# Two message products in one matmul instruction, and a gather loop whose jump back carries no hint

## The chip, the cores and the metric

The kernel runs on one core of one Trainium2 chip. The core has five instruction streams that run beside each other and wait for each other through semaphores: PE (TensorE, matrix products, with PEld for its weight loads), DVE (VectorE), ACT (ScalarE), POOL (GpSimd, which here also issues the gathers) and SP (SyncE, which issues plain transfers). The metric is the device time of one execution in microseconds (us); lower is better.

## The reference, cut to what matters

A graph of 3125 nodes with 256 features, 53,125 edges of 8 types, and behind it a feed-forward layer with 16 experts of which each node uses two.

```python
xn  = layernorm(x)
msg[d] = sum over edges (s -> d, type r) of  W[r] @ xn[s]
x   = x + msg + bias
l   = layernorm(x) @ gate_w + gate_b           # 16 logits per node
top2, weights = softmax(l), the best two, scaled to sum 1
x   = x + sum over the two experts e of  weight * w3[e]( silu(w1[e] y) * (w2[e] y) ),  y = layernorm(x)
```

`dst` is sorted, so the edges of one target node lie together.

## The kernel before, in words

The 53,125 edges are 425 chunks of 125. The 3125 nodes are 25 tiles of 125 target nodes, and a turn of the gather stage takes 17 chunks: six groups, of 3, 3, 3, 3, 3 and 2 chunks (`GROUPS`). All five engines run their own program, each with its own loop over the turns, and meet only through semaphores.

- POOL, `gather_turn` (L481): for each chunk one indirect transfer (L487) fetches 125 rows of the normalised table `x_tab` into `got`. The row numbers stand in `idx`. POOL waits once per group until DVE has written the group's numbers for that turn (`idx_ready`, L484). Nothing else holds it.
- PE, `window` (L1255): as soon as a group's chunks have landed and its one-hot keys are there, 12 (or 8) matmuls of 256 columns (L1265) add the rows of each target node and edge type.
- DVE, `add_window` (L899): adds that result into `store` (L909), and then copies the group's numbers of the next turn into `idx` (L911). It is this copy that lets POOL issue the same group a turn later.
- ACT, `take_tile` (L630) and DVE, `low_tile` (L917): when groups 0 to 2 of the next turn have been added, tile n is complete. ACT writes its rounded high part (L634), DVE the remainder, the low part (L923). Between these DVE's windows of groups 3 to 5 wait.
- PE, `messages` (L1269): the tile is multiplied by the 8 relation matrices. High and low parts are kept apart to hold the precision: for each of 8 relations and 2 halves of the depth, three matmuls of 256 columns, high by high, high by low, low by high (`PARTS`, L1228), all summed in the first 256 columns of one PSUM bank (L1277): 48 matmuls in a tile. The two halves of the matrices stand in `wT[:, 0]` and `wT[:, 1]`.
- DVE, `add_tile` (L930): one addition of these sums into `acc` (L932), then the statistics of the next normalisation (L935, L938). It stands in the turn just ahead of the last `add_window`, that of group 2.

PE's loop over turns 2 to 23 is L1329. Its `head_slot` argument pads the program so that the first instruction of the loop stands at the first slot of a fetch block, the unit in which the instructions of an engine are loaded. `hint_back_edge` puts one instruction at the top of each pass that announces the jump at the end of it. Turns 0, 1 and 24 are written out around the loop. In turn 24 the last two tiles are multiplied (L1337, L1338), and then come the logits of the last tiles, the choice of experts (`choose`, L965), the sorting of nodes by expert, and the expert stage: a PE loop over pairs of expert tiles (L1434) with 512-column matmuls (L1399) and 256-column ones (L1381). That loop has neither a hint nor a fixed slot. At the end each node gathers its two results (L557, L568).

Of the kernel before, what the change touches and what calls it, by code (L numbers as in the profile page):

```python
# [30 lines left out]
ALU = mybir.AluOpType  # L31
# [4 lines left out]
NODES, DIM, RELS = 3125, 256, 8  # L36
# [3 lines left out]
KT = DIM // P  # L40
HT = HIDDEN // P
TP = 125
TILES = NODES // TP
# [47 lines left out]
def build(nc, x, src, dst, etype, w_rel, b_rel, gate_w, gate_b, w1, w2, w3, out):  # L91
# [5 lines left out]
    with ExitStack() as ctx:  # L97
        def sb(name, shape, dt=F32):
            return ctx.enter_context(nc.sbuf_tensor(name, shape, dt))

        def sem(name):
            return ctx.enter_context(nc.semaphore(name))
# [13 lines left out]
        acc = sb("acc", [TP, TILES, DIM])  # L116
# [22 lines left out]
        wT = part_flat[:, 0:4 * RO].rearrange("p (h k n) -> p h k n", h=2, k=KT)  # L139
# [101 lines left out]
        ps = ctx.enter_context(nc.psum_tensor("ps", [P, 8, QW], F32))  # L241
# [48 lines left out]
        tile_high = sem("tile_high")  # L290
        tile_low = sem("tile_low")
        tile_summed = sem("tile_summed")
        acc_added = sem("acc_added")
        stats2_raw = sem("stats2_raw")
        stats2_begun = sem("stats2_begun")
# [76 lines left out]
        def node_tile(i, b, single):  # L372

            return nc.s_assert_within(i * single + b, 0, TILES - 1,
                                      skip_runtime_bounds_check_because="single is zero in general sweeps, b in a single one")
# [361 lines left out]
        def _(dve):  # L737
# [13 lines left out]
            v = nc.vector  # L751
# [175 lines left out]
            def tile_at(table, tile):  # L927
                return table[0:TP, bass.ds(tile, 1), :].rearrange("p a d -> p (a d)")

            def add_tile(n, tile, bank=MSG_BANK):  # L930
                dve.wait_ge(tile_summed, n + 2)
                v.tensor_tensor(tile_at(acc, tile), tile_at(acc, tile), ps[0:TP, bank, 0:DIM], ALU.add).then_inc(acc_added, 1)  # L932
                dve.wait_ge(acc_added, n + 2)
                dve.sem_inc(stats2_begun, 1)
                v.bn_stats(stat2[0:TP, :], tile_at(acc, tile)).then_inc(stats2_raw, 1)  # L935
                dve.wait_ge(stats2_raw, n + 1)
                dve.sem_inc(stats2_begun, 1)
                v.bn_aggr(mv2[0:TP, :], stat2[0:TP, :]).then_inc(stats2_done, 1)  # L938
# [48 lines left out]
            def turn(v0, i, b, w, parts=True, norm=True, last=False):  # L987
# [29 lines left out]
                if last:  # L1017
                    dve.wait_ge(logit_done, n + 1)
                    dve.sem_inc(stats2_begun, 1)
                    dve.wait_ge(tabs_zeroed, tab_stores * 16)  # L1020
                    choose(0, 0, TILES - 2, in_sweep(b * GEN_W + w, 0))
                    low_tile(v0 + i, last_high, last_low)
                    add_tile(n, node_tile(i - 1, b, single))
# [9 lines left out]
            with dve.Fori(0, tiles_n) as b:  # L1033
                with dve.Fori(0, wins_n) as w:
# [18 lines left out]
                    n = v0 + TILES - 1  # L1053
                    tile = node_tile(TILES - 2, b, single)
                    normalize2(n - 1, tile)
                    choose(1, 0, TILES - 2, in_sweep(b * GEN_W + w, CHOICE_STEPS))
                    add_gate_bias(n - 1, tile)
                    tile = node_tile(TILES - 1, b, single)
                    add_tile(n, tile, WIN_BANK[NG - 1])
                    normalize2(n, tile)  # L1060
                    add_gate_bias(n, tile)
# [159 lines left out]
        def _(pe):  # L1221
# [3 lines left out]
            mm = nc.tensor.matmul  # L1225
            PE_ONLY = bass.OrderedEngineSet([pe.engine])

            PARTS = ((0, 0), (0, 1), (1, 0))  # L1228
# [3 lines left out]
            for j in range(EJ):  # L1232
# [3 lines left out]
                for n in range(2):  # L1236
                    last = nc.tensor.transpose(ps[0:1, 2 + n, out_cols], ends[:, n, j:j + 1], ident[0:EQ, 0:EQ])
# [17 lines left out]
            def window(v0, turn, g):  # L1255

                c0, c1 = GROUPS[g]
                pe.wait_ge(win_added, (v0 + turn) * NG + g + 1)
                pe.wait_ge(hot_ready, (v0 + turn) * TC + c1)
                for c in range(c0, c1):  # L1260
                    pe.wait_ge(gathered[c], (v0 + turn + 1) * 16)
                for k in range(KT):
                    for c in range(c0, c1):
                        for a in range(2):
                            last = mm(ps[:, WIN_BANK[g], k * KEYS:(k + 1) * KEYS], got[0:CE, c, a * DIM + k * P:a * DIM + (k + 1) * P],  # L1265
                                      hot[0:CE, g % HOT, c - c0, :], start=(c == c0 and a == 0), stop=(c == c1 - 1 and a == 1))
                last.then_inc(group_done, 1)

            def messages(n, bank=MSG_BANK, high=tileT[:, 0, :, :, :], low=tileT[:, 1, :, :, :]):  # L1269

                pe.wait_ge(tile_low, n + 2)
                if bank == MSG_BANK:
                    pe.wait_ge(acc_added, n + 1)
                for r in range(RELS):
                    for k in range(KT):
                        for a, b in PARTS:
                            last = mm(ps[:, bank, 0:DIM], (high, low)[a][:, k, r, :], wT[:, b, k, r * DIM:(r + 1) * DIM],  # L1277
                                      start=(r == 0 and k == 0 and a + b == 0), stop=(r == RELS - 1 and k == KT - 1 and a == 1))
                last.then_inc(tile_summed, 1)

            def ranks(t0, t1):

                cols = slice(t0 * EXPERTS, t1 * EXPERTS)
                for bank, lhs in ((0, before), (1, ones)):
                    last = mm(ps[0:TP, bank, cols], lhs[0:TP, 0:TP], route[:, 3, cols], start=True, stop=True)
                return last

            def turn_x2(n):
                pe.wait_ge(xn2_ready, n + 1)
                pe.wait_ge(logit_done, n + 1)  # L1290
                for k in range(KT):
                    last = nc.tensor.transpose(ps[:, T_BANK, k * TP:(k + 1) * TP], xn2[0:TP, k * P:(k + 1) * P], ident[0:TP, 0:TP])
                last.then_inc(x2_turned, 1)

            def gate_logits(n):
                pe.wait_ge(x2T_ready, n + 1)
                for k in range(KT):
                    last = mm(ps[0:TP, GATE_BANK, 0:EXPERTS], x2T[:, k, :], gw_sb[:, k, :], start=(k == 0), stop=(k == KT - 1))
                last.then_inc(gate_done, 1)
# [6 lines left out]
            with pe.Fori(0, tiles_n) as b:  # L1306
                with pe.Fori(0, wins_n) as w:
                    v0 = (b * GEN_W + w) * TILES
                    for g in range(NG):
                        window(v0, 0, g)  # L1310
                    for g in range(HALF):
                        window(v0, 1, g)

                    def turn(i, norm=True):

                        window(v0, i, 3)
                        window(v0, i, 4)
                        window(v0, i, 5)
                        if norm:
                            turn_x2(v0 + i - 2)  # L1320
                        window(v0, i + 1, 0)
                        if norm:
                            gate_logits(v0 + i - 2)
                        messages(v0 + i - 1)
                        window(v0, i + 1, 1)
                        window(v0, i + 1, 2)

                    turn(1, norm=False)
                    with nc.Fori(2, TILES - 1, engines=PE_ONLY, hint_back_edge=True, head_slot={pe.engine: 0}) as i:  # L1329
                        turn(i)  # L1330
                    t = TILES - 1
                    window(v0, t, 3)
                    turn_x2(v0 + t - 2)
                    window(v0, t, 4)
                    gate_logits(v0 + t - 2)
                    window(v0, t, 5)
                    messages(v0 + t - 1)  # L1337
                    messages(v0 + t, WIN_BANK[NG - 1], last_high, last_low)  # L1338
                    turn_x2(v0 + t - 1)
                    gate_logits(v0 + t - 1)  # L1340
                    pe.wait_ge(choice_step, (b * GEN_W + w + 1) * (2 * CHOICE_STEPS))
                    ranks(0, TILES - 2)
                    turn_x2(v0 + t)
                    gate_logits(v0 + t)
# [7 lines left out]
            for n in range(2 * TILES):  # L1352
                if n == TILES:
                    pe.wait_ge(inv_hots, 3)
                last = mm(ps[:, 5, 0:2 * SLOT_TILES], low_hot[:, n, :], high_hot[:, n, :, :].rearrange("p a h -> p (a h)"),
                          start=(n == 0), stop=(n == 2 * TILES - 1))
# [102 lines left out]
```

## Time and profile before

| | |
|---|---|
| three runs | 1057.78, 1059.82, 1062.40 us; median 1059.82 |
| the profiled execution | 1060.19 us, of which the trace's span is 1058.5 |
| PE, PEld | 744.3 (70%), 643.2 (61%) us busy |
| DVE, ACT, POOL | 610.4 (58%), 347.5 (33%), 689.2 (65%) us busy |
| gathers of the gather stage | 425, first issue at 47.3, last at 599.0 us of the span |
| expert stage | about 673 to 1000 us |

Busy shares are means over stages with different limits. A group of instructions is shown by line, engine, operation, what it writes and reads, and how often; behind it its busy time, the mean of one, and the idle time of its engine just before it with what ended that. A wait "issue" is one for which the profile shows no other engine as the cause.

### The profile page before, as it was taken

To read this page: it belongs to the slowest core of one execution; us is meant where nothing else is said; L and a number is where in the kernel's file an instruction comes from. 1 tells how busy PE (TensorE), PEld (TensorE's weight loads), DVE (VectorE), ACT (ScalarE), POOL (GpSimd) and SP (SyncE) were. 2 spreads that over 40 slices of the span, in tenths; PEclk is the share of its full clock that TensorE was granted. 3 is DMA by queue.
4 is the path that set the end of the run, shared out by engine and by line. 5 is a ranking of instruction groups with operands and counts; after the bars stand their busy time and mean duration, and the time that the engine had idled before them with its cause. 6 is when DMAs were issued, how large, how long until landed. Compare 5 with 4: busy or idle time off the path is not lost.

```text
span 1058.5 us, 19196 instructions
## 1 busy us (share of the span) xinstructions
PE 744.3 (70%) x4904; PEld 643.2 (61%) x4905; DVE 610.4 (58%) x1597; ACT 347.5 (33%) x397; POOL 689.2 (65%) x621
## 2 busy tenths in 40 slices
PE   0357767788678887778877761589999799997500
PEld 0235656676566766667666651478888688886500
DVE  6777666766667656676575769534443344432433
ACT  5612344333444334443344433122222222322100
POOL 1177777777777777777777503584563868676476
PEclk9966898798987989878898785799999899998855
DMA  9454444544444333433343203376273466645346
GB/s 224 143 175 140 135 136 136 166 136 138 134 129 122 103 101 102 126 98 100 101 127 99 75 25 119 122 249 225 70 232 109 119 198 219 196 164 119 94 127 184
DMA packets 93629, 145.98 MB, mean 138 GB/s; under 512 B 13367, under 2 KB 67595, under 8 KB 93610
## 3 DMA queue, kind: packets, MB, share of 16 engines
q0 software_dynamic: 25968, 70.94, 24.0%
q1 hardware_dynamic: 50794, 59.48, 17.5%
q10 hardware_dynamic: 16848, 15.34, 4.5%
q8 instruction: 7, 0.11, 0.0%
q14 instruction: 12, 0.10, 0.0%
HBM read 109.90 MB, written 33.98 MB: 136 GB/s over the span
## 4 chain that ended last, share of the span: by engine, by line
PE 31%; issue 19%; POOL 16%; DMA 13%; DVE 10%; ACT 5%; DVEq 4%; POOLq 1%; ACTq 1%; SPq 0%
PE ps L1277 8%; PE ps L1399 8%; POOL got L487 8%; PE ps L1381 6%; PE ps L1265 6%; DMA y_tab<-ffn 5%; ACT part L634 4%; DMA got<-x_tab,idx 4%; POOL x_sb L557 2%; POOL store L568 2%; DVE store L909 2%; DVE part L923 2%; PE ps L1407 1%; DMA acc<-in_x 1%; DVE hot L891 1%
## 5 line engine op out<-in xcount | busy, mean ns | idle before, releaser
L487 POOL DMA_INDIRECT got<-x_tab,idx x425 | 423.4, 996 | 171.8 <-issue 156.5
L1265 PE MATMUL ps<-hot,got 125*128 125x256 f16 x1700 | 243.3, 304 | 134.9 <-DMA got<-x_tab,idx 111.8
L1265 PEld LDWEIGHTS ps<-hot,got 125*128 125x128 f16 x1700 | 174.7, 107 | 192.6 <-issue 125.5
L1399 PE MATMUL ps<-part,operands 128*128 x696 | 177.1, 404 | 1.2 <-DVE operands L1156 1.2
L1277 PE MATMUL ps<-part 128*128 128x256 f32 x1152 | 164.1, 308 | 0.0
L1277 PEld LDWEIGHTS ps<-part 128*128 128x128 f32 x1152 | 160.7, 218 | 0.2
L909 DVE TENSOR_TENSOR store<-store,ps 128x512 f32 x150 | 102.7, 685 | 100.3 <-PE ps L1265 93.9
L1399 PEld LDWEIGHTS ps<-part,operands 128*128 128x128 f32 x696 | 128.8, 192 | 26.7 <-issue 1.7
L923 DVE SCALAR_TENSOR_TENSOR part<-store,part 128x256 fp32r<-128x256 f32 x192 | 103.1, 613 | 65.3 <-ACT part L634 65.3
L891 DVE TENSOR_SCALAR hot<-key_row,pass,drel 125x256 f16<-125x256 f16 x425 | 125.7, 359 | 6.6 <-issue 5.8
L1381 PE MATMUL ps<-part,operands 128*128 x696 | 100.6, 295 | 27.8 <-DVE operands L1166 21.2
L634 ACT ACTIVATE part<-store 128x2048 fp32r x24 | 93.9, 3914 | 49.6 <-DVE store L909 49.6
L1381 PEld LDWEIGHTS ps<-part,operands 128*128 128x128 f32 x696 | 89.4, 196 | 31.2 <-issue 31.0
L619 ACT ACTIVATE dev<-mv,eps 125x1 f32<-125x1 f32 x25 | 7.4, 295 | 296.8 <-DVE mv L938 296.8
L510 POOL TENSOR_TENSOR part<-store,part 128x2048 fp32r<-128x2048 f32 (+1 forms) x28 | 97.8, 3494 | 2.3
L1166 DVE TENSOR_TENSOR operands<-ps,operands 128x512 fp32r<-128x512 f32 x58 | 40.1, 691 | 90.2 <-ACT operands L699 90.2
L699 ACT CAST operands<-ps 128x512 fp32r<-128x512 f32 x58 | 34.0, 586 | 176.3 <-DVE ffn L1162 136.9
L508 POOL TENSOR_SCALAR part<-store 128x2048 fp32r<-128x2048 f32 (+1 forms) x28 | 41.5, 1482 | 71.6 <-PE ps L1399 52.2
L521 POOL DMA_INDIRECT x_sb<-x_tab,oct_idx x64 | 61.0, 953 | 23.4 <-issue 16.8
L1162 DVE COPY ffn<-ps 128x256 f32<-128x256 f32 x58 | 24.6, 424 | 66.6 <-PE ps L1381 40.6
L1176 DVE TENSOR_TENSOR ffn<-ffn,ps 128x512 f32<-128x512 f32 x58 | 39.7, 685 | 38.5 <-PE ps L1399 31.2
L641 ACT COPY store<-store x25 | 56.2, 2248 | 0.0
(198 smaller groups left out, 699.0 us busy)
## 6 DMA issues: line engine op xcount, KB each, us to landing
store<-in_L_ffn_w SPq DMA_DIRECT2D x48, 512.0 KB, 5.8
xs_tab<-x_sb SPq DMA_DIRECT2D x16, 512.0 KB, 3.4
y_tab<-ffn SPq DMA_DIRECT2D x9, 896.0 KB, 4.4
ffn<-xs_tab ACTq DMA_DIRECT2D x59, 128.0 KB, 2.5
y_tab<-ffn ACTq DMA_DIRECT2D x58, 128.0 KB
got<-x_tab,idx POOLq DMA_INDIRECT x425, 2.8
acc<-in_x SPq DMA_DIRECT2D x5, 560.0 KB
x_tab<-got SPq DMA_DIRECT2D x5, 560.0 KB
```

What stands on the lines that cost most here:

```text
L487: nc.gpsimd.indirect_dma_start(got[:, c, :], None, x_tab, bass.IndirectOffsetOnAxis(ap=idx[:, c:c + 1], axis=0)).then_inc(gathered[c], 16)
L510: nc.gpsimd.tensor_tensor(part[:, 2 * k + 1, at:at + cols], whole, high.bitcast(F32), ALU.subtract).then_inc(done, 1)
L521: nc.gpsimd.indirect_dma_start(xg[:, u, :], None, x2_tab, bass.IndirectOffsetOnAxis(ap=oct_idx[:, u:u + 1], axis=0)).then_inc(oct_got[u // ...
L634: nc.scalar.activation(high, buffer(v, 0, P * RELS).rearrange("p k (n r) -> p k r n", r=RELS), ACT.Copy, scale=1.0 / SCALE).then_inc(tile_ ...
L641: nc.scalar.copy(buffer(v + 1, 0, BK - TK), buffer(v, TK, BK)).then_inc(moved_on, 1)
L891: v.tensor_scalar(hot[0:CE, g % HOT, c - GROUPS[g][0], :], key_row[0:CE, :], pass0[0:CE, 0:1], drel[0:CE, bass.ds(turn * TC + c, 1)], ALU. ...
L909: v.tensor_tensor(window, window, ps[:, WIN_BANK[g], :].rearrange("p (k n) -> p k n", k=KT), ALU.add).then_inc(win_added, 1)
L923: last = v.scalar_tensor_tensor(out=low[:, k, rels, :], in0=whole_sums[:, rels, :], scalar=1.0 / SCALE, in1=high[:, k, rels, :].bitcast(F3 ...
L1265: last = mm(ps[:, WIN_BANK[g], k * KEYS:(k + 1) * KEYS], got[0:CE, c, a * DIM + k * P:a * DIM + (k + 1) * P], hot[0:CE, g % HOT, c - c0, : ...
L1277: last = mm(ps[:, bank, 0:DIM], (high, low)[a][:, k, r, :], wT[:, b, k, r * DIM:(r + 1) * DIM], start=(r == 0 and k == 0 and a + b == 0), ...
L1381: last = mm(ps[:, Y_BANK, 0:DIM], hidT[:, a, k, :], part3[:, bass.ds(at + b, 1), k, :].rearrange("p a n -> p (a n)"), start=(k == 0 and a ...
L1399: last = mm(ps[:, UP_BANK + w, :], xsT[:, a, k, :], part12[:, bass.ds(at + b, 1), w, k, :].rearrange("p a n -> p (a n)"), start=(k == 0 an ...
```

## The change

`messages` now multiplies the high part by both halves of the matrix in one matmul of 512 columns, which fills both halves of the PSUM bank, and the low part by the high half in one of 256 columns into the second half: 32 matmuls for 48. The sum of a tile therefore stands in two halves, and `add_tile` adds them one after the other, with a wait between them since both write `acc`. PE's loop over the turns loses its hint; its fixed slot stays.

```diff
             def add_tile(n, tile, bank=MSG_BANK):
                 dve.wait_ge(tile_summed, n + 2)
-                v.tensor_tensor(tile_at(acc, tile), tile_at(acc, tile), ps[0:TP, bank, 0:DIM], ALU.add).then_inc(acc_added, 1)
+                v.tensor_tensor(tile_at(acc, tile), tile_at(acc, tile), ps[0:TP, bank, 0:DIM], ALU.add).then_inc(high_added, 1)
+                dve.wait_ge(high_added, n + 1)
+                dve.sem_inc(stats2_begun, 1)
+                v.tensor_tensor(tile_at(acc, tile), tile_at(acc, tile), ps[0:TP, bank, DIM:], ALU.add).then_inc(acc_added, 1)
                 dve.wait_ge(acc_added, n + 2)
...
+                both = ps[:, bank, :].rearrange("p (h d) -> p h d", h=2)
                 for r in range(RELS):
                     for k in range(KT):
-                        for a, b in PARTS:
-                            last = mm(ps[:, bank, 0:DIM], (high, low)[a][:, k, r, :], wT[:, b, k, r * DIM:(r + 1) * DIM],
-                                      start=(r == 0 and k == 0 and a + b == 0), stop=(r == RELS - 1 and k == KT - 1 and a == 1))
+                        mm(both, high[:, k, r, :], wT[:, :, k, r * DIM:(r + 1) * DIM],
+                           start=(r == 0 and k == 0), stop=False)
+                        last = mm(ps[:, bank, DIM:], low[:, k, r, :], wT[:, 0, k, r * DIM:(r + 1) * DIM],
+                                  start=False, stop=(r == RELS - 1 and k == KT - 1))
...
-                    with nc.Fori(2, TILES - 1, engines=PE_ONLY, hint_back_edge=True, head_slot={pe.engine: 0}) as i:
+                    with nc.Fori(2, TILES - 1, engines=PE_ONLY, head_slot={pe.engine: 0}) as i:
```

On DVE, in the loop over the turns, the end of a turn before: the one-hot keys are written, `add_tile` follows, and then `add_window` of group 2 begins with its register work.

```order
L932 ISA
L932 TENSOR_TENSOR acc<-acc,ps 125x256
L935 BN_STATS stat<-acc 125x6
L938 BN_AGGR mv<-stat 125x2
L906 REGISTER_ALU
```

The same place now, with the line numbers of the changed kernel:

```order
L933 ISA
L933 TENSOR_TENSOR acc<-acc,ps 125x256
L936 TENSOR_TENSOR acc<-acc,ps 125x256
L939 BN_STATS stat<-acc 125x6
L942 BN_AGGR mv<-stat 125x2
L907 REGISTER_ALU
```

One addition more stands ahead of the statistics and of the window of group 2; nothing is moved.

On PE, the entry of the loop over the turns before, from the end of turn 1 to the first matmuls of group 3 (the unconditional branch enters the loop):

```order
L1329 ISA
L1329 UNCONDITIONAL_BRANCH
L1329 BRANCH_PREFETCH_HINT
L1329 ISA
L1259 ISA
L1261 ISA
L1265 MATMUL ps<-hot,got 128x256 x12
```

And now:

```order
L1335 ISA
L1335 UNCONDITIONAL_BRANCH
L1335 ISA
L1263 ISA
L1265 ISA
L1269 MATMUL ps<-hot,got 128x256 x12
```

The hint is gone from the top of a pass, and the rest of the entry stands as it was. Counted in the built programs with weight loads, waits and register work, a pass of this loop has 273 instructions before and 240 now. What stands behind it in PE's program moves with it: the first instruction of the expert loop (L1434) is the 842nd from the head of the gather loop before, and the 745th now.

## Rows read from the trace of the kernel before

**Rows 1.** Busy time by stretch: PE, PEld, DVE, ACT, POOL, then granted clock and DMA.

```profile
90.00:600.00 510.00, 390.21 (x2800) 337.86 (x2798) 335.84 (x985) 198.61 (x137) 390.77 (x391) 0.85 0.42 122
600.00:648.00 48.00, 24.12 (x143) 21.29 (x141) 35.03 (x85) 23.04 (x18) 0.00 (x0) 0.71 0.25 82
700.00:990.00 290.00, 268.79 (x1622) 236.31 (x1621) 114.58 (x215) 80.43 (x162) 182.14 (x110) 0.97 0.53 164
```

**Rows 2.** Instruction groups by line, POOL alone, 90.2 to 599.95 us.

```profile
L487 POOL DMA_INDIRECT got<-x_tab,idx x391 | 390.8, 999 | 119.1 <-issue 105.4 <-DVE idx L911 13.7
```

**Rows 3.** Waits from 100 to 590 us: total us, times, longest us.

```profile
PE ps L1265 <- DMA got<-x_tab,idx: 102.6, 69, 3.1
POOL got L487 <- issue: 101.8, 334, 0.3
POOL got L487 <- DVE idx L911: 12.8, 42, 0.3
```

**Rows 4.** Timeline of one turn: start, us, engine, line, operation, [idle before].

```profile
230.13 1.27 POOL L487 DMA_INDIRECT got<-x_tab,idx  x1 [0.30 <-issue]
231.65 0.17 DVE L911 COPY idx<-gidx 125x3 int32 x1
...
235.45 1.04 POOL L487 DMA_INDIRECT got<-x_tab,idx  x1 [0.30 <-DVE idx L911]
```

**Rows 5.** Timeline of PE, 233 to 239 and 737.7 to 741 us.

```profile
232.73 5.56 PE L1277 MATMUL ps<-part 128*128 128x256 f32 x45
238.13 1.05 PE L1265 MATMUL ps<-hot,got 125*128 125x256 f16 x8
...
737.78 3.01 PE L1399 MATMUL ps<-part,operands 128*128 x12
740.62 0.38 PE L1367 MATMUL ps<-ident,ffn 128*128 128x128 f32 x2
```

**Rows 6.** Timeline of DVE in a turn of the loop.

```profile
220.09 0.41 DVE L932 TENSOR_TENSOR acc<-acc,ps 125x256 f32 x1
220.65 0.43 DVE L935 BATCH_NORM_STATS2 stat<-acc 125x6 f32 x1
```

**Rows 7.** Timeline of the last turn and what follows it.

```profile
595.67 0.41 DVE L932 TENSOR_TENSOR acc<-acc,ps 125x256 f32 x1
...
597.39 0.69 DVE L909 TENSOR_TENSOR store<-store,ps 128x512 f32 x1 [0.39 <-issue]
...
598.32 3.91 ACT L634 ACTIVATE part<-store 128x2048 fp32r x1 [0.99 <-DVE store L909]
...
614.07 4.27 DVE L923 SCALAR_TENSOR_TENSOR operands<-store,operands 128x256 fp32r<-128x256 f32 x8 [0.58 <-ACT operands L634]
618.26 0.41 DVE L932 TENSOR_TENSOR acc<-acc,ps 125x256 f32 x1
...
618.39 7.42 PE L1277 MATMUL ps<-part,operands 128*128 128x256 f32 x48 [3.22 <-DVE operands L923]
...
627.23 0.17 DVE L951 TENSOR_TENSOR logit<-ps,gb_sb 125x16 f32 x1 [2.81 <-PE ps L1298]
627.55 0.42 DVE L932 TENSOR_TENSOR acc<-acc,ps 125x256 f32 x1
...
648.42 8.71 POOL L526 TENSOR_TENSOR x_sb<-got,tile 125x3200 f16<-125x3200 f16 x1 [48.52 <-DVE got L1110]
```

**Rows 8.** The chain of work that ended last, share of the span by line.

```profile
PE ps L1277 8%; PE ps L1399 8%; POOL got L487 8%; PE ps L1381 6%; PE ps L1265 6%; DMA y_tab<-ffn 5%; ACT part L634 4%; DMA got<-x_tab,idx 4%; POOL x_sb L557 2%; POOL store L568 2%; DVE store L909 2%; DVE part L923 2%; PE ps L1407 1%; DMA acc<-in_x 1%; DVE hot L891 1%
```

**Rows 9.** Instruction queues: whole run, 60 to 128, 110 to 133 us; a 128 KB transfer.

```profile
q8 instruction: 7, 0.11, 0.0%
...
q8 instruction: 3, 0.05, 0.3%
...
q14 instruction: 1, 0.01, 0.1%
...
ffn<-xs_tab ACTq DMA_DIRECT2D x59, 128.0 KB, 2.5
```

More of the change, by code:

```diff
@@ L292, in build @@
         tile_summed = sem("tile_summed")
+        high_added = sem("high_added")
         acc_added = sem("acc_added")
```

## The prediction

> **What bounds the kernel now.** I read the busy time by stretch first. From 90 to 600 us, the loop over the turns, no engine is above 77%: POOL and PE have about 390 us each of 510, DVE 336 [rows 1]. So the mean does not say who sets the pace, and I went to what each engine waits for.
>
> POOL's gathers, grouped by line, settle it. 391 gathers are busy 390.8 us and the idle time ahead of them is 119.1 [rows 2], together 509.9 us: the whole of the 509.75 us from 90.2 to 599.95. The waits say what kind of idle that is: 334 + 42 pauses before a gather, and the longest of either kind is 0.3 us [rows 3]. POOL pays a fixed 0.30 us between two gathers and is never held beyond it. In one turn's timeline the same 0.30 is put down to DVE's copy of row numbers (L911), but that copy began at 231.65 and took 0.17, and the gather came only at 235.45 [rows 4]: the numbers had been there for 3.63 us. This is about the narrowest place of a turn. PE in the same stretch has 69 waits on landed gathers, 102.6 us [rows 3], about 4.7 us in each of 22 turns. POOL is the bound here, and PE and DVE follow.
>
> The chain of waits reads otherwise: it gives 8% of the span to the messages (L1277), as much as to the gathers [rows 8]. It follows the last signal back, and inside a turn that signal is often DVE's. Because no gather is late, I trust the gap and not the chain for this stretch; that choice is the second rival.
>
> After 599 us no gather of this stage is left, and the chain from PE to DVE to ACT and back is what counts. From 700 to 990 us PE is busy 268.79 of 290 [rows 1]: the expert loop is bound by PE.
>
> **The change part by part.**
>
> *Message matmuls, 32 for 48, 25 times.* A tile now takes 16 matmuls of 512 columns and 16 of 256. 45 matmuls of 256 columns ran from 232.73, and the next work began to be counted at 238.13: 5.40/45 = 0.120 us each. Twelve of 512 columns ran in the expert stage from 737.78 to 740.62, 2.84/12 = 0.237 us [rows 5]. The time goes by columns: 48 x 0.120 = 5.76 before, 16 x (0.237 + 0.120) = 5.71 now, 0.05 us less for a tile. These rows are of other operands of the same shape and type, so I keep two bounds: a wide matmul as cheap as a narrow one (16 x 0.12 = 1.9 us less), and 0.25 us each (0.2 us more). I take 0.05, by the nearest row. In 22 turns even 1.9 us is only more waiting for gathers.
>
> *A second addition in `add_tile`, 25 times.* The first took 0.41 us at 220.09, and the statistics that wait for it began at 220.65, 0.56 us after it began [rows 6]. The second is the same operation behind the same kind of wait: +0.57 us. Inside the loop it stands ahead of the window of group 2, and behind it are queued that window (L909) and its copy of row numbers (L911); POOL waits for the copy. The narrowest slack is 3.63 us, so 0.57 us does not reach POOL. If that cover were gone, it would cost 22 x 0.57 = 12.5 us.
>
> There is one way past the slack: a gather beside some DVE work takes longer, 1.27 us at 230.13 [rows 4], and 1.04 at 235.45, against the mean 0.999 [rows 2]. Another addition on DVE could slow some, and shifted DVE work could free some. I price it at -0.2 to +0.2 us for each of 22 turns, and take nothing.
>
> *The hint and the fetch block of the gather loop.* A pass of PE has 273 instructions before and 240 now. Seven instruction packets of 0.11 MB in all, 16 KB each, came to PE in the whole run [rows 9], and an instruction is 64 bytes in the built program: 256 instructions in a block. So 273 needed two blocks and 240 from a block's first slot lie in one. Three of PE's packets fall in 60 to 128 us [rows 9], at the entry of the loops; the gather loop's later passes brought none. There is no fetch in this loop to be saved, and what a jump costs more or less stands beside 4.7 us of waiting a turn. Nothing, on either side, up to 4.7 us a turn.
>
> *The tail.* `add_tile` stands at 595.67, 618.26 and 627.55 [rows 7]. The first is followed by the window at 597.39, by ACT's high part at 598.32 and so on to the last messages at 618.39: on the path, +0.57. The one at 618.26 lies in front of a DVE gap of 2.81 us before 627.23: hidden. The one at 627.55 has DVE's own work behind it, choice and sorting, up to POOL at 648.42, which waits for DVE: +0.57. The messages at 618.39 are on the path: -0.05 (bounds -1.9 and +0.2). Those before them end ahead of a PE gap of 3.22 us and are hidden. Sum: 0.57 + 0.57 - 0.05 = **+1.1 us** (bounds -0.8 and +1.4).
>
 If that cover fails, the first rival prices it.
>
> *Sum.* The profiled execution took 1060.19 us: the span of 1058.5 and 1.7 around it. With +1.1 it is 1061.3; the median of the runs is 0.4 below that execution, and I give **1060.8 us** in terms of the median: no change that can be measured. About 0.5%, 5.3 us, is what a measurement of this kernel can tell from none.
>
> **The rivals.**
>
> *1. The expert loop fetches its blocks again (slower).* The mechanism: 27 passes, each jumping from the second block back into the first; if TensorE's instruction store no longer holds that first block, each pass waits for 16 KB. Upper price: the landing time of a 128 KB transfer, 2.5 us [rows 9]. Lower: three packets took 0.3% of 16 engines over 68 us [rows 9], 0.003 x 16 x 68/3 = 1.1 us each. 27 x 2.5 = +68, so 1128 us; 27 x 1.1 = +30, so 1090; with two fetches in a pass 135, so 1195. PE is the bound there [rows 1], so nothing would hide it. It decides from the point at which the store holds fewer than both blocks. For it: the loop straddles for the first time. Against it: DVE's straddling loop, and that the two-block gather loop drew nothing in 22 passes, although that one had a hint, which may be why. The Trainium skill (Runtime: NRT & Kernel Launch, section Instruction fetch mechanics) says that a taken branch to a page outside the current window of two pages forces a fetch before execution goes on, that the store fills in order, and that prefetch is purely sequential. The same section gives TensorE a store of 128 KiB, by which eight such blocks would stay and nothing be fetched; by a window of two pages that has moved on with the prefetch it would be the price above. DVE's single packet in 110 to 133 us agrees with the milder reading; no run here shows a straddling loop of TensorE without a hint.
>
> *2. The loop over the turns is a ring of PE, DVE and POOL (slower).* The chain's 8% for messages speaks for it [rows 8]. Then each turn gains 0.57 and loses 0.05: 22 x 0.52 = +11.4, with the tail 1072 us. It decides from the point where the copy comes later than POOL wants it, 3.63 us away; the pauses of at most 0.3 us speak against it [rows 3].
>
> *3. Matmuls cost by their number, and PE bounds (faster).* 25 x 16 x 0.12 = 48 us less on PE. The chain holds 8% of 1058.5 = 85 us of the 25 x 5.76 = 144 us of messages, 59%: -28 us, with the additions 1033 us. Against it stand both the 0.237 us of a wide matmul [rows 5] and PE's waiting.
>
> **How the numbers follow.** No change: 0.82. First rival 0.09, second 0.04, third 0.05 with smaller gains of its kind. The forecast's own range takes the two bounds of the slowed gathers (22 x 0.2 = 4.4 either way) and of the tail: 1060.8 - 4.8 and 1060.8 + 4.7, about **1056 to 1066 us**; it leaves out the rivals, under 2 in 10. Slower by over 0.5% is the first two, 0.13; faster the third, 0.05.
>
> **What would show it.** POOL's gaps still 0.30 and 391 gathers in about 510 us: the bound holds; gaps above 0.3 put down to L911 would be the second rival. A 512-column matmul at L1281 near 0.237 us: the columns; near 0.12: the third. A second addition of 0.41 us and the statistics 1.1 us after the first begins; PE's waits on gathers as long as before. The stretch from the last gather to POOL's 48th-microsecond end (599 us, to POOL's L526, 648.42) longer by about 1. Some seven packets in PE's instruction queue: no refetch; about 30 or more, with PE idle at the top of each pass of the expert loop: the first rival, and my forecast wrong by more than its range.

## The result, and the profile after

The changed kernel takes 1072.79 us (median of 10 runs, 1067.01 to 1076.73) where the kernel before took 1059.52 in the same comparison (10 runs): a ratio of 1.0125 with a 95% interval of 1.0101 to 1.0148, 13.3 us slower. The forecast was 1060.8, with a range to 1066. The profiled execution took 1075.82 us, its span is 1074.0.

I start where the prediction had put the bound. The first two lines are the waits of POOL's gathers in the changed kernel from 100 to 590 us (total us, times, longest us), the others the longest of PE in the same stretch; in [rows 3] stand those of before.

```profile
POOL got L488 <- issue: 92.3, 301, 0.5
POOL got L488 <- DVE idx L912: 32.8, 69, 1.8
```

```profile
PE ps L1269 <- DMA got<-x_tab,idx: 43.9, 33, 2.5
PE ps L1304 <- ACT x2T L629: 36.3, 17, 3.3
PE ps L1281 <- DVE part L924: 16.4, 19, 1.2
PE ps L1298 <- DVE xn L950: 10.5, 14, 1.0
```

POOL is held now: the wait for DVE's copy of row numbers is up to 1.8 us long where no pause was above 0.3. And PE's waits have changed their owner: 102.6 us on gathers have become 43.9, and 63 us on ACT and DVE have come in their place. PE now waits less for gathers, and POOL, which had waited for nobody, waits for DVE. That is the signature of a bound that has moved.

How much it costs stands in one group of the page, the gathers by line (busy, mean ns, then idle before). First the changed kernel, then the kernel before, whole run:

```profile
L488 POOL DMA_INDIRECT got<-x_tab,idx x425 | 419.8, 988 | 185.8 <-issue 150.5
```

```profile
L487 POOL DMA_INDIRECT got<-x_tab,idx x425 | 423.4, 996 | 171.8 <-issue 156.5
```

14.0 us more idle, of which 1.4 lie ahead of the first gather (it came at 48.73 us, before at 47.31), and 3.6 us less busy: the gather stage is 9.0 us longer. In POOL's timeline of the changed kernel 15 gathers behind the first come after a pause of over 0.35 us, and what they waited beyond the usual 0.30 is 12.7 us in sum, the whole of the other 12.6. The rest of the way to the tail is in the next rows: DVE's and POOL's timeline from the last turn on, beside [rows 7].

```profile
610.31 0.40 DVE L933 TENSOR_TENSOR acc<-acc,ps 125x256 f32 x1
...
633.76 0.80 PE L1281 MATMUL ps<-part,operands 128*128 128x512 f32 x1 [4.36 <-DVE operands L924]
...
643.14 0.17 DVE L955 TENSOR_TENSOR logit<-ps,gb_sb 125x16 f32 x1 [2.77 <-PE ps L1304]
...
664.90 8.72 POOL L527 TENSOR_TENSOR x_sb<-got,tile 125x3200 f16<-125x3200 f16 x1 [54.62 <-DVE got L1114]
```

Before, the addition at 595.67 came 4.2 us ahead of the end of the last gather (599.90); now the one at 610.31 comes with it (610.27). So PE, DVE and ACT have fallen 4.3 us behind POOL during the loop. From there to POOL's L527 it takes 54.59 us for 52.75, 1.8 more. The sum: 1.4 + 9.0 + 4.3 + 1.8 = 16.5, which is 664.90 - 648.42; what follows L527 gives 1.0 back, and the spans differ by 15.5. This execution lies 3 us above the median, and its 1.4 at the start is no part of the change.

**One turn of the new bound.** The timeline of the changed kernel, a turn of the loop:

```profile
408.71 3.91 ACT L635 ACTIVATE part<-store 128x2048 fp32r x1 [0.99 <-DVE store L910]
...
412.83 4.29 DVE L924 SCALAR_TENSOR_TENSOR part<-store,part 128x256 fp32r<-128x256 f32 x8 [2.71 <-ACT part L635]
...
415.39 0.61 PE L1304 MATMUL ps<-gw_sb,x2T 128*125 128x16 f32 x4 [2.73 <-ACT x2T L629]
...
417.17 0.80 PE L1281 MATMUL ps<-part 128*128 128x512 f32 x1 [1.17 <-DVE part L924]
...
417.98 0.63 PE L1281 MATMUL ps<-part 128*128 128x512 f32 x1
...
418.62 0.63 PE L1281 MATMUL ps<-part 128*128 128x512 f32 x1
...
424.92 0.39 PE L1281 MATMUL ps<-part 128*128 128x512 f32 x1
...
425.27 0.39 PE L1281 MATMUL ps<-part 128*128 128x512 f32 x1
...
425.62 6.29 PE L1269 MATMUL ps<-hot,got 125*128 125x256 f16 x56
427.60 0.69 DVE L910 TENSOR_TENSOR store<-store,ps 128x512 f32 x1 [4.57 <-PE ps L1269]
...
428.82 0.41 DVE L933 TENSOR_TENSOR acc<-acc,ps 125x256 f32 x1
429.38 0.42 DVE L936 TENSOR_TENSOR acc<-acc,ps 125x256 f32 x1 [0.15 <-DVE acc L933]
429.95 0.43 DVE L939 BATCH_NORM_STATS2 stat<-acc 125x6 f32 x1
...
431.09 0.69 DVE L910 TENSOR_TENSOR store<-store,ps 128x512 f32 x1 [0.39 <-PE ps L1269]
...
432.02 3.91 ACT L635 ACTIVATE part<-store 128x2048 fp32r x1 [0.99 <-DVE store L910]
```

Read it as a circle, in which each piece of work waits for the one before it and the last lets the first begin again: ACT's high part (408.71), DVE's low part behind it (to 417.1), the messages (417.17 to 425.62), the window of group 1 on PE, its addition on DVE (427.60), `add_tile` (428.82), the addition of group 2 (431.09), and ACT's high part of the next tile (432.02). Nothing in it waits for a gather. It took 23.31 us, and POOL's own turn is 22.17 (391 gathers are 23 turns of 17, 509.9/23) [rows 2].

The kernel before has the same circle. One of its turns went round almost unhindered:

```profile
399.89 3.92 ACT L634 ACTIVATE part<-store 128x2048 fp32r x1 [0.99 <-DVE store L909]
...
404.01 4.31 DVE L923 SCALAR_TENSOR_TENSOR part<-store,part 128x256 fp32r<-128x256 f32 x8 [2.69 <-ACT part L634]
...
415.05 2.79 PE L1265 MATMUL ps<-hot,got 125*128 125x256 f16 x24
...
417.03 0.69 DVE L909 TENSOR_TENSOR store<-store,ps 128x512 f32 x1 [2.68 <-PE ps L1265]
...
419.96 0.69 DVE L909 TENSOR_TENSOR store<-store,ps 128x512 f32 x1 [0.38 <-PE ps L1265]
...
420.89 3.90 ACT L634 ACTIVATE part<-store 128x2048 fp32r x1 [0.99 <-DVE store L909]
```

From L634 to L634 it is 21.00 us, 1.2 less than POOL wants. Only the messages came a little late in it: they began at 408.50, 0.18 us after the low part had ended (408.32). Such turns alternate with longer ones, most of about 23.4 us, in which the last gathers of group 0 land later against the low part, and the messages begin later with them (2.2 us behind the low part in the next turn). The 2.31 us between 23.31 and 21.00 come from two places: 0.56 from the second addition (L909 to L909 was 2.93, L910 at 427.60 to L910 at 431.09 is 3.49), and 1.90 from the messages, 6.55 before (408.50 to 415.05) and 8.45 now; -0.15 from the rest.

And the messages are not longer because of what they compute. A pair of one wide and one narrow matmul takes 0.64 us at their start (417.98 to 418.62) and 0.35 at their end (424.92 to 425.27): the first is TensorE at the lower of its two clocks (1.2 GHz), the second at the upper (2.4 GHz). TensorE had stood idle 2.73 us for ACT and 1.17 for DVE just ahead of them. Its granted clock was 1.00 in the first of these waits, 0.69 in the second (416.00 to 417.17), and 0.50 for the first 5.83 us of the messages. The row holds the time, PE's busy time, the granted clock and the DMA:

```profile
417.17:423.00 5.83, 5.83 (x18) 0.50 0.28 76
```

Before, the wait stood one step earlier, ahead of the window of group 0, and TensorE ran from that window straight into the messages. They too began at the lower clock, but left it sooner: 0.50 from 408.50 to 410.00, 0.99 from there to 415.05. PE's timeline of the kernel before:

```profile
405.95 2.05 PE L1265 MATMUL ps<-hot,got 125*128 125x256 f16 x12 [2.48 <-DMA got<-x_tab,idx]
407.79 0.86 PE L1298 MATMUL ps<-gw_sb,x2T 128*125 128x16 f32 x4
408.50 6.71 PE L1277 MATMUL ps<-part 128*128 128x256 f32 x48
```

The granted clock from 90 to 600 us is 0.82 now, against 0.85 [rows 1]. The Trainium skill (Advanced Engine Details and Errata, section Clock Domains) says that the clock of the array is gated to 1.2 GHz when it is idle. The trace agrees, with 0.64 us a pair behind the waits and 0.35 later in the same messages; it also shows the lower clock granted for 5.83 us in which TensorE was at work.

Over three turns, from the group of L635 in the changed kernel at 400 to 490 us (first and last start):

```profile
L635 ACT ACTIVATE part<-store x4: 3904/3912/3913, 408.7 to 476.9; 128x2048 fp32r x4
```

(476.9 - 408.7)/3 = 22.73 us a turn, 0.56 above POOL's 22.17, with messages of 8.45, 7.16 and 8.01 us. That this equals the 0.57 of the addition is chance: the excess is the whole circle against POOL, not one of its parts, and with the same addition in place it can be gone, as the experiments show.

### The profile page after: what moved, and what is told of

Read it like the earlier page. It is cut to its first block, busy times and chain, and to the rows that moved or that the text cites. A ratio compares the mean times of both kernels' runs of the same rounds, so it can differ in the third digit from the quotient of the medians.

```text
span 1074.0 us, 18424 instructions
## 1 busy us (share of the span) xinstructions
PE 756.8 (70%) x4504; PEld 631.9 (59%) x4505; DVE 619.3 (58%) x1622; ACT 347.3 (32%) x397; POOL 685.6 (64%) x621
## 4 chain that ended last, share of the span: by engine, by line
PE 37%; issue 16%; DMA 11%; DVE 11%; POOL 11%; ACT 8%; DVEq 3%; ACTq 1%; POOLq 1%; SPq 0%
PE ps L1281 10%; PE ps L1405 8%; PE ps L1269 7%; ACT part L635 7%; PE ps L1387 6%; DMA y_tab<-ffn 5%; PE ps L1283 5%; POOL got L488 4%; DVE part L924 4%; POOL x_sb L558 2%; POOL store L569 2%; DVE store L910 2%; DMA got<-x_tab,idx 2%; DMA acc<-in_x 1%; DMA xs_tab<-x_sb 1%
## 5 line engine op out<-in xcount | busy, mean ns | idle before, releaser
L1269 PE MATMUL ps<-hot,got 125*128 125x256 f16 x1700 | 220.5, 292 | 68.0 <-DMA got<-x_tab,idx 57.5
L1269 PEld LDWEIGHTS ps<-hot,got 125*128 125x128 f16 x1700 | 171.2, 104 | 111.5 <-issue 77.5
L1281 PE MATMUL ps<-part 128*128 128x512 f32 x384 | 184.0, 504 | 17.1 <-DVE part L924 17.1
L910 DVE TENSOR_TENSOR store<-store,ps 128x512 f32 x150 | 102.8, 685 | 104.0 <-PE ps L1269 101.5
L1283 PE MATMUL ps<-part 128*128 128x256 f32 x384 | 127.6, 332 | 0.0
L892 DVE TENSOR_SCALAR hot<-key_row,pass,drel 125x256 f16<-125x256 f16 x425 | 123.5, 360 | 5.9 <-issue 5.6
L1281 PEld LDWEIGHTS ps<-part 128*128 128x128 f32 x384 | 95.8, 249 | 43.8 <-DVE part L924 19.2
L635 ACT ACTIVATE part<-store 128x2048 fp32r x24 | 93.8, 3908 | 48.6 <-DVE store L910 48.6
L1283 PEld LDWEIGHTS ps<-part 128*128 128x128 f32 x384 | 96.1, 250 | 0.0
L522 POOL DMA_INDIRECT x_sb<-x_tab,oct_idx x64 | 61.0, 953 | 23.4 <-issue 16.8
```

The costliest lines, as they stand in the source:

```text
L522: nc.gpsimd.indirect_dma_start(xg[:, u, :], None, x2_tab, bass.IndirectOffsetOnAxis(ap=oct_idx[:, u:u + 1], axis=0)).then_inc(oct_got[u // ...
L635: nc.scalar.activation(high, buffer(v, 0, P * RELS).rearrange("p k (n r) -> p k r n", r=RELS), ACT.Copy, scale=1.0 / SCALE).then_inc(tile_ ...
L892: v.tensor_scalar(hot[0:CE, g % HOT, c - GROUPS[g][0], :], key_row[0:CE, :], pass0[0:CE, 0:1], drel[0:CE, bass.ds(turn * TC + c, 1)], ALU. ...
L910: v.tensor_tensor(window, window, ps[:, WIN_BANK[g], :].rearrange("p (k n) -> p k n", k=KT), ALU.add).then_inc(win_added, 1)
L1281: mm(both, high[:, k, r, :], wT[:, :, k, r * DIM:(r + 1) * DIM], start=(r == 0 and k == 0), stop=False)
L1283: last = mm(ps[:, bank, DIM:], low[:, k, r, :], wT[:, 0, k, r * DIM:(r + 1) * DIM], start=False, stop=(r == RELS - 1 and k == KT - 1))
```

## Experiments

The theory (A): the turn is set by that circle, and two things together push it past POOL, the second addition and messages that run longer at the lower clock. The rivals: the wide matmuls by themselves (B), and the missing hint or the moved program (C).

**Without the second addition.**

```diff
-                v.tensor_tensor(tile_at(acc, tile), tile_at(acc, tile), ps[0:TP, bank, 0:DIM], ALU.add).then_inc(high_added, 1)
-                dve.wait_ge(high_added, n + 1)
-                dve.sem_inc(stats2_begun, 1)
-                v.tensor_tensor(tile_at(acc, tile), tile_at(acc, tile), ps[0:TP, bank, DIM:], ALU.add).then_inc(acc_added, 1)
+                v.tensor_tensor(tile_at(acc, tile), tile_at(acc, tile), ps[0:TP, bank, 0:DIM], ALU.add).then_inc(acc_added, 1)
```

> The changed kernel without the second addition and its wait; the second half of each sum is left out of the result. Theory A (a ring of PE, DVE and ACT sets the turn: the tile's high and low part, the messages, the window of group 1, the additions, the window of group 2, and again; it is 14.9 us plus the messages, which last 7.1 to 8.5 us because TensorE has stood idle just ahead of them and starts them at the lower clock): the ring loses 0.57 us, 22.7 becomes 22.1 to 22.2, level with POOL's 22.15 a turn, so 1060 to 1063 us. Theory B (the 512-column matmuls by themselves run slower here or hold the clock down; the addition only adds its 0.57): the messages stay at 7 to 8.5 us and the time at 1068 or more. Theory C (the missing hint or the moved program costs the time): 1072, as the changed kernel.

Measured: 1060.05 us against 1059.80, ratio 1.0002 (0.9983 to 1.0022). All of the loss is gone, with joined matmuls and without the hint. POOL's group and PE's waits on it, 100 to 590 us:

```profile
L488 POOL DMA_INDIRECT got<-x_tab,idx x425 | 422.9, 995 | 172.0 <-issue 153.8
```

```profile
PE ps L1266 <- DMA got<-x_tab,idx: 98.5, 67, 3.0
```

172.0 us of idle is what before has, and PE waits for gathers again. B and C fall. A finer point: in the first half of this run the messages took about 7.0 and 8.2 us in turn (7.6 on average) and still nothing was lost. So messages at the lower clock alone don't do it either: by these numbers a round would be some 22.05 us (21.00, with messages of 7.6 for 6.55), just under 22.17.

**Two additions, narrow matmuls, hint.**

```diff
-                        mm(both, high[:, k, r, :], wT[:, :, k, r * DIM:(r + 1) * DIM],
-                           start=(r == 0 and k == 0), stop=False)
+                        if r == 0 and k == 0:
+                            mm(both, high[:, k, r, :], wT[:, :, k, r * DIM:(r + 1) * DIM], start=True, stop=False)
+                        else:
+                            for b in range(2):
+                                mm(ps[:, bank, b * DIM:(b + 1) * DIM], high[:, k, r, :], wT[:, b, k, r * DIM:(r + 1) * DIM],
+                                   start=False, stop=False)
...
-                    with nc.Fori(2, TILES - 1, engines=PE_ONLY, head_slot={pe.engine: 0}) as i:
+                    with nc.Fori(2, TILES - 1, engines=PE_ONLY, hint_back_edge=True, head_slot={pe.engine: 0}) as i:
```

> Two additions as in the changed kernel, but the messages as narrow matmuls again: 47 instead of 32, one of them 512 columns wide since it opens both halves; the hint is back too. Theory A: the addition alone pushes the ring past POOL, TensorE then waits for ACT and DVE just ahead of the messages, and they stretch to 7 to 8.5 us with narrow matmuls as well: 1068 to 1074. Theory B: messages of 6.2 to 6.9 us as in the kernel before, POOL's gaps at 0.30, 1060 to 1062. Theory C: 1060 to 1062.

Measured: 1073.13 us against 1059.80, ratio 1.0112 (1.0074 to 1.0151): the loss of the changed kernel, with neither of the two things that its name speaks of. One call of the messages in PE's timeline, beginning and end:

```profile
417.73 0.80 PE L1282 MATMUL ps<-part 128*128 128x512 f32 x1 [0.76 <-DVE part L924]
...
418.54 0.63 PE L1285 MATMUL ps<-part 128*128 128x256 f32 x2
...
419.18 0.63 PE L1285 MATMUL ps<-part 128*128 128x256 f32 x2
...
425.74 0.72 PE L1269 MATMUL ps<-hot,got 125*128 125x256 f16 x5
```

8.01 us with 47 matmuls, three narrow ones in 0.64 us (418.54 to 419.18) at the lower clock, just as a wide and a narrow one. The addition is the trigger, and joining the matmuls neither costs nor gains anything that these intervals could show.

**The hint back in the changed kernel.**

```diff
-                    with nc.Fori(2, TILES - 1, engines=PE_ONLY, head_slot={pe.engine: 0}) as i:
+                    with nc.Fori(2, TILES - 1, engines=PE_ONLY, hint_back_edge=True, head_slot={pe.engine: 0}) as i:
```

> The changed kernel with the hint at the top of a pass again, nothing else. Theories A and B: 1071 to 1074, as the changed kernel, gaps on POOL as long. Theory C: 1060 to 1063.

Measured: 1075.91 us against 1059.80, ratio 1.0144 (1.0105 to 1.0183); the interval overlaps that of the changed kernel. The hint plays no part that can be measured.

**TensorE kept at work ahead of the messages.** The two additions stay where they are; eight matmuls on constant data fill PE's wait for ACT. They write the bank of the messages, so PE's wait for the sums to be added moves ahead of them.

```diff
-                if bank == MSG_BANK:
+                if bank == MSG_BANK and not warmed:
                     pe.wait_ge(acc_added, n + 1)
...
                         window(v0, i + 1, 0)
                         if norm:
+                            pe.wait_ge(acc_added, v0 + i)
+                            for _ in range(WARM):
+                                mm(ps[:, MSG_BANK, :].rearrange("p (h d) -> p h d", h=2), wT[:, 0, 0, 0:P], wT[:, :, 0, 0:DIM],
+                                   start=True, stop=True)
                             gate_logits(v0 + i - 2)
-                        messages(v0 + i - 1)
+                        messages(v0 + i - 1, warmed=norm)
```

> The changed kernel with 8 matmuls of 512 columns more in each pass, between the window of group 0 and the gate logits, where TensorE waits 2.7 to 3.3 us for ACT; they write the message bank, which the messages then start anew. The messages begin no later, but TensorE no longer stands idle just ahead of them. Theory A (two parts: the addition's 0.57, and messages that start at the lower clock since TensorE waited): the messages come down from 7.1 to 8.5 us to about 6.6 or less, the ring to 14.9 + 6.6 = 21.5, below POOL's 22.15, and the time to 1058 to 1062 although both additions stand where they stood. Rival (the stretched messages are a mere consequence, or the clock does not answer to this work): messages still above 7 us on average and 1070 to 1075.

Measured: 1062.15 us against 1057.31, ratio 1.0047 (1.0028 to 1.0066), so some 5 us of loss where the changed kernel has 13. PE's timeline of a turn, and POOL's group:

```profile
407.36 2.81 PE L1332 MATMUL ps<-part 128*128 128x512 f32 x8
410.00 0.51 PE L1305 MATMUL ps<-gw_sb,x2T 128*125 128x16 f32 x4
410.36 0.48 PE L1282 MATMUL ps<-part 128*128 128x512 f32 x1
...
416.00 1.27 PE L1270 MATMUL ps<-hot,got 125*128 125x256 f16 x10
```

```profile
L488 POOL DMA_INDIRECT got<-x_tab,idx x425 | 422.8, 995 | 171.7 <-issue 156.8
```

The messages take 5.64 us, 0.35 us a pair, and the granted clock is 1.00 throughout:

```profile
410.36:416.00 5.64, 5.64 (x35) 1.00 0.33 93
```

POOL's idle time is 171.7 us, that of the kernel before: inside the loop the loss is gone with both additions in place. More work on TensorE made the loop faster. The expectation of 1058 to 1062 was for the whole time and was a little too low. The gathers end at 599.18 us, but POOL's L527 comes at 650.76, 3.1 us more behind them than before. Of these, 1.3 are the tail with its two additions, which was not touched: from the addition at 596.72 to L527 it is 54.04 us for 52.75. The other 1.8 stand ahead of it, since that addition comes 2.5 us before the end of the gathers where it had come 4.2 before. This execution is at 1060.96 us the fastest of the five, so it does not show where the rest of the 5 us lies.

**The additions one window earlier.** DVE stands idle for 4.57 us ahead of the window of group 1 (427.60 above), the last 2 of them after the messages have ended (425.62), while PE computes that window. The sums are ready by then.

```diff
-                    if at == len(groups) - 1 and parts and not last:
+                    if at == len(groups) - 2 and parts and not last:
                         add_tile(n, node_tile(i - 1, b, single))
```

> The changed kernel with the two additions and the statistics one window earlier, ahead of the window of group 1, where DVE stands idle for some 2 us while PE computes that window. Theory A: at least 1.7 us leave the ring (22.7 becomes 21 or less even with messages of 7 to 8 us), POOL sets the turn again at 22.15 with gaps of 0.30: 1058 to 1062. Theory B: messages still 7 to 8.5 us long, but also off the bound: 1060 to 1064, which does not tell it from A; the length of the messages in the trace does. Theory C: 1070 to 1073.

Measured: 1055.05 us against 1059.80, ratio 0.9955 (0.9933 to 0.9978). It is faster than both kernels. DVE's timeline:

```profile
413.03 0.42 DVE L933 TENSOR_TENSOR acc<-acc,ps 125x256 f32 x1 [1.90 <-PE ps L1283]
...
415.31 0.69 DVE L910 TENSOR_TENSOR store<-store,ps 128x512 f32 x1 [0.39 <-issue]
...
416.72 0.69 DVE L910 TENSOR_TENSOR store<-store,ps 128x512 f32 x1
```

The two windows now stand 1.41 us apart instead of 3.49, and the additions run while PE computes the window of group 1. The first of the two comes 0.7 us later behind the messages than it did (412.59 to 415.31, for 425.62 to 427.60), so some 1.3 us have left that part of the circle, less than the 1.7 expected. POOL's idle time is 172.3 us. The gathers are busy 418.5 us for 423.4. The whole gain is more than the theory had said, which only led back to 1058 to 1062.

**Where does the extra gain come from?** The same move in the kernel before, and then three kernels side by side: the fast one again, narrow matmuls with two early additions, and joined matmuls with one early addition. The edits are those shown above, put together.

> The kernel before with its one addition and the statistics ahead of the window of group 1, nothing else. Theory A: the ring was never the bound there, so the gaps of POOL stay at 0.30; what the moved addition gave the changed kernel beyond the 1060 (1055.1) came from shifted DVE work beside the gathers and from the tail, so it comes here too, without the joined matmuls: 1053 to 1057. Rival (the joined matmuls gave it): 1059 to 1061.

Measured: 1056.55 us against 1057.31, ratio 1.0000 (0.9982 to 1.0017). The move alone gives nothing there, so the first branch of this expectation failed.

> The kernel of add_before_group1 once more (both additions and the statistics ahead of the window of group 1, joined matmuls), beside the next two on one chip: 1053 to 1057 by every theory, and a gather stage about 4 us shorter than before's, its gathers slowed by 17 us in sum where before has 21 to 22.

Measured: 1055.55 us against 1058.13, ratio 0.9972 (0.9949 to 0.9995).

> Narrow matmuls (47), hint, two additions, both ahead of the window of group 1. Theory A1 (the second addition shifts DVE's long low-part work beside fewer gathers; the matmuls play no part): gathers slowed by some 17 us in sum, 1053 to 1057, as early_again. Rival A2 (the joined matmuls do it, since they end at another time): 20 to 22 us as in before_add_group1, 1057 to 1060.

Measured: 1055.08 us, ratio 0.9967 (0.9948 to 0.9985).

> Joined matmuls and one addition (the second half of each sum is left out of the result), ahead of the window of group 1. Theory A1: 20 to 22 us of slowed gathers as with the one addition of before_add_group1, 1056 to 1060. Rival A2: some 17 us, 1053 to 1056.

Measured: 1057.82 us, ratio 0.9991 (0.9969 to 1.0013). The groups of POOL in these four, in the same order:

```profile
L487 POOL DMA_INDIRECT got<-x_tab,idx x425 | 422.2, 994 | 172.7 <-issue 154.1
```

```profile
L488 POOL DMA_INDIRECT got<-x_tab,idx x425 | 420.4, 989 | 172.7 <-issue 151.7
```

```profile
L488 POOL DMA_INDIRECT got<-x_tab,idx x425 | 421.1, 991 | 172.7 <-issue 149.2
```

```profile
L488 POOL DMA_INDIRECT got<-x_tab,idx x425 | 422.9, 995 | 172.0 <-issue 156.5
```

Idle time is the same in all; the gathers themselves are 1 to 2.5 us shorter in sum with two early additions, and those two kernels are the ones whose interval lies below 1. The joined matmuls make no difference between them. But the same kernel had 418.5 us in one profile and 420.4 in the next, so the difference between two additions and one is no larger than that between two profiles. So neither reading of these expectations is settled. That two early additions are some 0.3% faster than before is measured; their intervals overlap that of one early addition, so whether they are faster than one is not shown, and where the gain comes from stays open.

## Why the prediction was wrong, step by step

**The step that failed** is "The narrowest slack is 3.63 us, so 0.57 us does not reach POOL." The slack was read rightly, but it is a stock and not a rate. It shows how far the circle of PE, DVE and ACT runs ahead of POOL in that turn; whether it stays so is told only by comparing the time of one round of the circle with one turn of POOL. The comparison was there to be made: a round of 21.00 us against 22.17, a margin of 1.2. The addition takes 0.56 of it. What is left would have been enough for messages of 6.55 us, not for messages of 7.1 to 8.5, 7.9 on average. Once the circle is slower, the stock drains turn by turn: from the copy of group 3 to its gather it is 2.8 us in turns 3 and 4, 1.9 in turns 5 and 6, 1.1 in turn 7 and 0.8 in turn 8, and at 237.22 us nothing of use is left:

```profile
237.22 0.94 POOL L488 DMA_INDIRECT got<-x_tab,idx  x1 [1.22 <-DVE idx L912]
```

The copy L912 began at 236.25 and took 0.18; the gather follows 0.79 us behind its end, after a pause of 1.22 instead of 0.30. Later pauses reach 1.75. With 0.79 us between a copy and a gather that waits for it, only 2.84 of the 3.63 us could be used up.

**The term that was missing** is the clock. The messages were costed at 0.05 us less, from rows at the upper clock, with bounds of -1.9 and +0.2. The columns were right: 0.35 us a pair measured, 0.357 worked out. But the bounds held only the shape of a matmul, and not how long the messages would run at the lower clock. In these runs that went with whom PE waited for just ahead of them, and this is what a shift of 0.57 us on another engine changed. The rows of before had shown it: the 7.42 us of the last messages in [rows 7], against 5.76, and in the loop itself 6.1 to 6.9. The messages of [rows 5] began at 232.02, and their first three matmuls, which the row of 45 leaves out, took 0.71 us at a granted clock of 0.59.

**PE's waiting as a cover.** That what a jump costs "stands beside 4.7 us of waiting a turn" was said of the hint, and there it held. As a picture of the whole it misled: in the unhindered turn of before (399.89 to 420.89) PE ran from the window of group 0 at 405.95 through the messages and the windows of groups 1 and 2 without a wait, and that is the stretch of PE that lies on the circle. Its waits lay ahead of the other windows.

**The rivals.** The second rival had been given a chance of 0.04. Its 1072 us came out, but by luck, since only a part of its mechanism did: there is a ring, but it goes through ACT and not through POOL. Its price of 22 x 0.52 is not how the loss arises: 0.57 us more on a round of 21.00 stays under 22.17, and with the messages at the upper clock both additions cost the loop nothing. That the chain of waits named the messages as much as the gathers [rows 8] was a true warning, set aside too lightly. The third rival fell (0.35 us a pair). The first rival fell too: the instruction queue of PE in the changed kernel, whole run,

```profile
q8 instruction: 6, 0.10, 0.0%
```

has 6 packets where there were 7. The expert loop lies across two blocks without a hint, and the last packet came between 709 and 710 us, early in that stage; from there to 1010 us none followed, so its passes fetched nothing again. By the window of two pages of the Trainium skill (Runtime: NRT & Kernel Launch, section Instruction fetch mechanics) nothing had to be fetched as long as both blocks stay in it, and by its 128 KiB for TensorE neither; the trace agrees with both readings and does not tell them apart.

**What held.** The second addition: 0.56 us from the first to the second, the statistics 1.13 after the first (428.82, 429.38, 429.95). The hint: no effect that could be measured. The slowed gathers: taken as nothing, with 4.4 us either way; the gathers were 3.6 us less busy. The tail: +1.1 was forecast, 1.84 measured. The two additions came as worked out (2 x 0.57); the mis-sized term is again the last messages, -0.05 forecast: from their start to the logits it is 9.38 us (633.76 to 643.14) against 8.84, so +0.54. The last 0.16 stand ahead of these messages.

## What to carry to other kernels

Where engines run beside a bound in a loop, don't compare a delay with the slack of one turn; find the circle of waits that closes without the bounding engine, time one unhindered round, and compare it with the bound's own turn. Ask of each TensorE stage in such a circle at which clock it runs, and what it waits for just ahead of it: here, when the margin was nearly used up, the waits moved there and the stage got longer, which used up the rest. Work that is added to a circle can be put where the engine that runs it waits for the next link: here, one window earlier, it cost nothing.

## What the runs showed of the hardware that was not expected

A stage of TensorE took 8.45 us in one run and 5.64 in another, with the same matmuls. In the first, TensorE had stood idle for 2.73 and 1.17 us ahead of it, and its granted clock was 0.50 for the first 5.83 us; in the second, eight matmuls of no use filled the wait, and the clock was 1.00 throughout. At the lower level one wide and one narrow matmul took as long as three narrow ones, 0.64 us.
